# Token tiles, queries and the third layer norm transposed by DMA, half of the softmax denominators inverted on VectorE

**Trace summary.** One profiled execution on the slowest core, in us unless ns is written; L12 is line 12 of the kernel. 1 busy time (PEld: TensorE's weight loads), 2 busy tenths in 40 slices (PEclk: granted clock), 3 DMA queues, 4 the chain that ended last, 5 costly groups with the idle time before them and its releaser, 6 DMA issues.

```text
span 1950.4 us, 29690 instructions; the slowest of 8 cores (1936.2 to 1950.4 us)
## 1 busy us (share of the span) xinstructions
PE 1855.4 (95%) x9815; PEld 928.2 (48%) x10004; DVE 946.6 (49%) x1734; ACT 976.3 (50%) x1237; POOL 501.7 (26%) x724
## 2 busy tenths in 40 slices
PE   4999999999879999999999999999999999999997
PEld 2456666666534444444444444444444444444443
DVE  5786655555416784555555555555552121030316
ACT  3452799999892245666666666666661000000004
POOL 0000333333330003444444444444442000000000
PEclk9999999999999999999999999999999999999999
DMA  9730161110246426555554444444448645555566
GB/s 198 177 120 9 31 114 24 23 23 23 34 78 161 158 70 108 109 109 108 108 108 87 87 87 87 87 87 87 87 87 193 142 76 76 76 76 77 77 136 262
DMA packets 41542, 188.50 MB, mean 97 GB/s; under 512 B 4753, under 2 KB 5137, under 8 KB 33073
## 3 DMA queue, kind: packets, MB, share of 16 engines
q0 software_dynamic: 30592, 121.71, 37.2%
q1 hardware_dynamic: 10802, 64.87, 9.7%
HBM read 285.13 MB, written 23.07 MB: 158 GB/s over the span
## 4 chain that ended last, share of the span: by engine, by line
PE 85%; DMA 4%; ACT 4%; issue 3%; DVE 3%; ACTq 0%; DVEq 0%; POOL 0%; POOLq 0%; SPq 0%
PE ps L825 38%; PE ps L833 20%; PE ps L739 6%; PE ps L681 5%; PE ps L617 4%; PE ps L701 4%; ACT slab L971 3%; PE ps L566 2%; DMA slab<-dsc 2%; PE ps L553 2%; DMA slab<-wk_p 1%; DMA slab<-xb 1%; PE ps L637 1%; PE ps L541 1%; PE ps L775 1%
## 5 line engine op out<-in xcount | busy, mean ns | idle before, releaser
L825 PE MATMUL ps<-slab 128*128 128x512 bf16 x3403 | 746.5, 379 | 9.6 <-ACT slab L1034 6.0
L825 PEld LDWEIGHTS ps<-slab 128*128 128x128 bf16 x3472 | 339.4, 98 | 416.5 <-issue 7.8
L833 PE MATMUL ps<-slab 128*128 128x512 bf16 x2007 | 444.9, 382 | 10.0 <-DVE slab L1275 7.8
L833 PEld LDWEIGHTS ps<-slab 128*128 128x128 bf16 x2048 | 201.3, 98 | 253.4 <-issue 14.9
L1034 ACT COPY slab<-ps 128x512 f32<-128x512 f32 x310 | 181.0, 585 | 260.7 <-PE ps L825 260.6
L971 ACT ACTIVATE slab<-ps 128x1024 bf16<-128x1024 f32 (+1 forms) x288 | 272.2, 975 | 26.7 <-PE ps L681 21.4
L897 ACT ACTIVATE lnt<-mv,epsv 128x1 f32<-128x1 f32 x40 | 11.9, 298 | 508.3 <-DVE negm L1453 435.3
L1026 ACT ACTIVATE slab<-slab,qt 128x2048 bf16<-128x2048 bf16 x124 | 241.5, 1997 | 15.7 <-DMA slab<-wg_p 15.2
L681 PE MATMUL ps<-slab 65*128 65x512 bf16 (+7 forms) x768 | 166.1, 318 | 24.3 <-ACT slab L971 23.9
L457 POOL TENSOR_TENSOR slab<-slab,mask_s 128x128 bf16<-128x128 bf16 (+1 forms) x320 | 120.1, 385 | 263.8 <-ACT slab L971 261.7
L1275 DVE TENSOR_SCALAR slab<-slab 128x2048 bf16<-128x2048 bf16 x68 | 45.2, 691 | 279.2 <-DMA slab<-wd_p 239.6
(11 more groups left out here) (115 smaller groups left out, 1698.0 us busy)
## 6 DMA issues: line engine op xcount, KB each, us to landing
slab<-wg_p POOLq DMA_DIRECT2D x64, 512.0 KB, 7.0
slab<-wu_p POOLq DMA_DIRECT2D x64, 512.0 KB, 6.9
slab<-wd_p POOLq DMA_DIRECT2D x64, 512.0 KB, 5.9
slab<-xb SPq DMA_DIRECT2D x16, 1024.0 KB, 7.3
slab<-wq_p POOLq DMA_DIRECT2D x8, 1024.0 KB, 9.3
slab<-wo_p POOLq DMA_DIRECT2D x4, 2048.0 KB, 27.3
slab<-xown SPq DMA_DIRECT2D x8, 1024.0 KB, 8.2
x2scr<-slab SPq DMA_DIRECT2D x8, 1024.0 KB, 5.4
```

The source lines that it names most:

```text
L825: ins = e.matmul(bank(c, chain_bank(n, name)), weight(n, wn)[:, k * 128:(k + 1) * 128], tokens(tn, k), start=(k == 0 and m not in AFTER), ...
L833: return e.matmul(bank(c, DBANK[tt]), hdown(c, ib)[:, tt * 128:(tt + 1) * 128], c.wd[(hq * 16 + i) % DS][:, ic * 512:(ic + 1) * 512], star ...
```

**Starting point.**

| | before |
|---|---|
| median of 3 | 1950.28 us |
| profiled execution | 1951.97 us |
| its span on the slowest core | 1950.4 us |
| TensorE busy | 1855.4 us (95%) |
| ScalarE busy | 976.3 us (50%) |
| VectorE busy | 946.6 us (49%) |
| GpSimd busy | 501.7 us (26%) |

**Computes.**

```python
x = x + ln(attn(ln(x)))
x = x + ln(ffn(ln(x)))
# attn: q, k, v = x @ wq, x @ wk, x @ wv; rope on q and k; causal softmax(q k^T / 8) v; @ wo
# ffn:  (silu(x @ Wg^T) * (x @ Wu^T)) @ Wd^T,  W = (w - 128) * scale
```

**Change tried.** Token tiles 5 to 15, all queries, and the third layer norm are transposed by DMA, issued from SyncE, from SBUF to SBUF. TensorE's transposes and the copies out of PSUM go with them. The norm of token tiles 5 to 15 is applied by ScalarE and no longer by VectorE, and GpSimd copies a core's own tokens of them out. The loads of the query and output weights are issued at other steps, the first two output weights in four parts. Of each head the denominators of the first 512 queries are inverted by VectorE's reciprocal, those of the second as before.

```diff
 sp_program:
+    def xt(t):
+        e.wait_ge(s.ln_done, t + 1)
+        e.wait_ge(s.v_mm, t - FS + 1)
+        if t >= NK + FS:
+            e.wait_ge(s.own_cp, t - NK - FS + 1)
+        e.dma_start_transpose(out=c.fm[t % FS].rearrange("p (d o) -> p d o", d=16),
+                              in_=c.l1[t % 2]).then_inc(s.xt_in[t % 2], 16)
...
+    for g in range(NG):
+        if g >= 2:
+            e.wait_ge(s.s_mm, 36 * (g - 1))
+        elif g == 0:
+            e.wait_ge(s.own_cp, NX - NK)
+        for hf in range(2):
+            e.wait_ge(s.q_rot, g * 2 + hf + 1)
+            e.dma_start_transpose(out=c.qT128[g % 2][:, hf * 2048:(hf + 1) * 2048].rearrange("p (a t) -> p a t", a=16),
+                                  in_=c.qrot[g][:, hf].rearrange("p h t r -> p (h t r)")).then_inc(s.q_in[hf], 16)
...
+        e.wait_ge(s.l3_done, p + 1)
+        e.dma_start_transpose(out=c.ln3.rearrange("p (d o) -> p d o", d=16)[:, :, p * 128:(p + 1) * 128],
+                              in_=c.l3[p % 2]).then_inc(s.l3_in[p % 2], 16)
 pool_program:
+    def own(t):
+        wait_xt(c, e, t)
+        e.tensor_copy(out=c.xown_t.rearrange("p (d o) -> p d o", d=16)[:, :, t * 64:(t + 1) * 64],
+                      in_=c.fm[t % FS].rearrange("p (d o) -> p d o", d=16)[:, :, 0:64]).then_inc(s.own_cp, 1)
...
-        if g == 3:
-            for k in range(2):
-                e.dma_start(out=c.wo[k], in_=c.wo_p[k]).then_inc(s.wo_inA, 16)
...
+        for g in range(2, NG):
+            if i == 36 * (g - 2) + 2:
                 wq_load(g)
-        if i == q_slot(NG - 1, NP - 1) + 6:
+        for k in range(4):
+            if i == 36 * (k + 2) + 13:
+                wo_part(k)
+        if i == 36 * (NG - 1) + 3:
             wo_load()
 pe_program:
-        if t + 1 < NX:
-            xt_tr(t + 1)
         k_mm(t)
...
         if st == 0:
-            e.wait_ge(s.q_ev, g * 4 + 2)
+            e.wait_ge(s.q_in[0], 16 * (g + 1))
         if st == 2:
-            e.wait_ge(s.q_ev, g * 4 + 4)
+            e.wait_ge(s.q_in[1], 16 * (g + 1))
...
-            for pp in range(4):
-                if i == tr_slot(g, pp):
-                    q_trs(g, pp)
...
-        l3_tr(p - 1)
...
-    e.wait_ge(s.l3_evA, 4)
-    e.wait_ge(s.l3_evB, 4)
+    wait_l3(c, e, 3)
     e.wait_ge(s.o_ev, 31)
     gate_mm(0, 0)
     up_mm(0, 0)
     e.wait_ge(s.o_ev, 32)
     gate_mm(1, 0)
-    l3_tr(NP - 1)
     up_mm(1, 0)
-    e.wait_ge(s.l3_evA, NP)
-    e.wait_ge(s.l3_evB, NP)
+    wait_l3(c, e, NP - 1)
 act_program:
+    def norm(t):
+        k = t % 2
+        rstd(t)
...
+        e.activation(out=c.l1[k], in_=c.xt[t % XS], func=ACT.Identity, bias=c.nmr[:, k:k + 1],
+                     scale=c.rstd[:, k:k + 1]).then_inc(s.ln_done, 1)
...
-        for ch in range(2):
-            h, st = divmod(i - LAG, 9)
-            if i >= LAG and st == (2, 8)[ch]:
-                inv_den(h, ch)
+        h, st = divmod(i - LAG, 9)
+        if i >= LAG and st == 8:
+            inv_den(h, 1)
 dve_program:
-        e.wait_ge(s.den_rdy, 2 * h + ch + 1)
+        if ch == 0:
+            dr = 64 - nr
+            if h >= 1:
+                e.wait_ge(s.att_done, 2 * h - 1)
+            e.wait_ge(s.pv_mm, last_pv(h, 0) + 1)
+            own.inc(e.reciprocal(out=c.rden[nr:nr + 64, 0:512], in_=bank(c, 4)[dr:dr + 64, :]))
+            own.wait()
+        else:
+            e.wait_ge(s.den_rdy, h + 1)
```

More of the change, by code:

```diff
@@ L34 @@
 QSTART = [0, 4, 9, 13, 18, 22, 27, 31]
-TRSLOT = [29, 34, 43, 47]
-TRBANK = [7, 6, 6, 7]
 BOUND = 8
@@ L121 @@
 SEMS = """eye_in ones_in const_in wo_inA wo_inB dsc_in gs_in out_st
-eye_rdy ln_mv ln_rstd ln_done xt_tr xt_ev k_mm v_mm k_rd k_rot v_ev kt_tr kt_ev
-kn_rdy kn_t kn_diag kn_b q_mm q_rd q2_rdy c_rdy q_rot q_tr q_ev
+eye_rdy ln_mv ln_nm ln_rstd ln_nmr ln_done own_cp xt_tr xt_ev k_mm v_mm k_rd k_rot v_ev kt_tr kt_ev
+kn_rdy kn_t kn_diag kn_b q_mm q_rd q2_rdy c_rdy q_rot
 s_mm exp_done mask_done pv_mm den_rdy att_done
-o_mm o_ev o_mv o_rstd x2_add x2_mv x2_rstd l3_done l3_tr l3_evA l3_evB
+o_mm o_ev o_mv o_rstd x2_add x2_mv x2_rstd l3_done
 wz g_mm u_mm silu_done h_done wz_d
@@ L129 @@
 self_dve self_act self_pool""".split()
-GROUPS = [("x_in", XS), ("wk_in", 4), ("wv_in", 4), ("wq_in", 2), ("xo_in", 2), ("x2_st", 2),
+GROUPS = [("x_in", XS), ("wk_in", 4), ("wv_in", 4), ("wq_in", 2), ("q_in", 2), ("xo_in", 2), ("x2_st", 2), ("xt_in", 2), ("l3_in", 2),
           ("x2_in", NP), ("wc_in", 2), ("w_in", WB),
@@ L193, in build_nc @@
         c.qT = [vb((168 + 8 * i) * KB, 4096, 65) for i in range(2)]
+        c.qT128 = [vb((168 + 8 * i) * KB, 4096) for i in range(2)]
         c.p = [vb((184 + 2 * i) * KB, 1024) for i in range(PS)]
@@ L204, in build_nc @@
         c.ksq = vb(194 * KB, 512)
-        c.qrot = vb(198 * KB, 264 * NP)
+        c.qrot = [vb((144 if g < NG - 1 else 152) * KB, 4096).rearrange("p (f h t r) -> p f h t r", f=2, h=4, t=4)
+                  for g in range(NG)]
         c.wo = [vb((56 + 16 * i) * KB, 8192) for i in range(4)]
@@ L287, in bank, with wait_xt, wait_l3 @@
     return c.ps[i // 2][0:parts, (i % 2) * 512:(i % 2 + n) * 512]
+def wait_xt(c, e, t):
+    if t < NK:
+        e.wait_ge(c.s.xt_ev, t + 1)
+    else:
+        e.wait_ge(c.s.xt_in[t % 2], 16 * ((t - NK) // 2 + 1))
+def wait_l3(c, e, p):
+    for k in range(2):
+        e.wait_ge(c.s.l3_in[k], 16 * ((p - k) // 2 + 1))
 def k_bank(t):
@@ L295, in q_bank @@
     return [7, 7, 7, 0, 1, 3, 0, 1][p] if g == 0 else 6 + p % 2
-def tr_bank(g, pp):
-    return 4 + pp % 2 if g == 0 else TRBANK[pp]
 def q_slot(g, p):
     return 36 * (g - 1) - QOFF + QSTART[p]
-def tr_slot(g, pp):
-    return 36 * (g - 1) - QOFF + TRSLOT[pp]
 UNITS = [(0, 0), (1, 0), (0, 1), (1, 1)]
@@ L375, in sp_program @@
             e.dma_start(out=c.mask_s[:], in_=c.mask).then_inc(s.const_in, 16)
-    e.wait_ge(s.q_mm, 7 * NP)
+        if t - XS >= NK:
+            xt(t - XS)
+    for t in range(NX - XS, NX):
+        xt(t)
+    for g in range(NG):
[7 more added lines that the diff above has]
+                                  in_=c.qrot[g][:, hf].rearrange("p h t r -> p (h t r)")).then_inc(s.q_in[hf], 16)
+    for hf in range(2):
+        e.wait_ge(s.q_in[hf], 16 * NG)
     e.dma_start(out=c.xo[0], in_=c.xown[0:128, :]).then_inc(s.xo_in[0], 16)
@@ L431, in pool_program @@
         e.dma_start(out=c.wv[:, k * 2048:(k + 1) * 2048], in_=c.wv_p[k]).then_inc(s.wv_in[k], 16)
-    e.wait_ge(s.ln_done, NK + 2)
     def wq_load(g):
@@ L436, in wq_load, with wo_part @@
         e.dma_start(out=c.wq[g % 2], in_=c.wq_p[g]).then_inc(s.wq_in[g % 2], 16)
-        if g == 3:
-            for k in range(2):
-                e.dma_start(out=c.wo[k], in_=c.wo_p[k]).then_inc(s.wo_inA, 16)
+    def own(t):
+        wait_xt(c, e, t)
+        e.tensor_copy(out=c.xown_t.rearrange("p (d o) -> p d o", d=16)[:, :, t * 64:(t + 1) * 64],
+                      in_=c.fm[t % FS].rearrange("p (d o) -> p d o", d=16)[:, :, 0:64]).then_inc(s.own_cp, 1)
+    for t in range(NK, NX):
+        own(t)
+        if t == 10:
+            wq_load(0)
+    def wo_part(k):
+        cols = slice((k % 2) * 4096, (k % 2 + 1) * 4096)
+        e.dma_start(out=c.wo[k // 2][:, cols], in_=c.wo_p[k // 2, :, cols]).then_inc(s.wo_inA, 16)
     def wo_load():
         e.wait_ge(s.q_mm, NG * NP)
+        e.wait_ge(s.q_in[1], 16 * NG)
         for k in range(2, 4):
@@ L459, in masks @@
         ins.then_inc(s.mask_done, 1)
-    for g in range(3):
-        wq_load(g)
+    wq_load(1)
     e.wait_ge(s.const_in, 80)
@@ L465, in pool_program @@
         masks(i)
-        for g in range(3, NG):
-            if i == q_slot(g - 2, NP - 1) + 6:
+        for g in range(2, NG):
+            if i == 36 * (g - 2) + 2:
                 wq_load(g)
-        if i == q_slot(NG - 1, NP - 1) + 6:
+        for k in range(4):
+            if i == 36 * (k + 2) + 13:
+                wo_part(k)
+        if i == 36 * (NG - 1) + 3:
             wo_load()
@@ L545, in k_mm @@
     def k_mm(t):
-        e.wait_ge(s.xt_ev, t + 1)
+        wait_xt(c, e, t)
         if t >= NK - 1:
@@ L587, in pe_program @@
     for t in range(NK):
-        if t == NK - 1:
-            xt_tr(NK)
         v_mm(t)
@@ L598, in q_mms @@
             if g == 0:
-                e.wait_ge(s.xt_ev, 2 * p + 2)
+                if 2 * p + 1 < NK:
+                    e.wait_ge(s.xt_ev, 2 * p + 2)
+                else:
+                    e.wait_ge(s.own_cp, 2 * p + 2 - NK)
                 if p in (0, 5):
@@ L603, in q_mms @@
                 if p in (3, 4):
-                    e.wait_ge(s.xt_ev, NX)
+                    e.wait_ge(s.xt_ev, NK)
                 if p in (1, 2, 6, 7):
@@ L611, in q_mms @@
                     e.wait_ge(s.kt_ev, NX)
[L612 to L615, removed]
         for dm in range(lo, hi):
@@ L661, in pe_program @@
         q_mms(0, p, 0, 16)
-    q_trs(0, 0)
-    q_trs(0, 1)
     def scores(i):
@@ L680, in scores @@
             for cc, q0, n, off in STEPS[st][b]:
```

(79 more changed lines are left out.)

**After the run.** Run time went down by 1.4%.

The kernel with the change takes 1927.15 us (median), before 1950.24 us, on the same chip: a ratio of 0.9864 with a 95% interval from 0.9815 to 0.9914, so 23 us faster, but by less than 2%. (Of the executions of either kernel, those in which one half of the chip ran at a lower TensorE clock are left out of the ratio.)

What follows compares the result with a forecast made beforehand. The prediction took the kernel as bound by TensorE. Projections 9, attention 20 and third norm 4, less 1 us for starting the attention, made 32 us, from 1950.3 to about 1918 us, 8 in 10 between 1896 and 1952.

Steps and rivals of the forecast that it cites:

- the 9 us of the projections: Token stage before the attention: eleven token tiles of transposes, 9.8 us, leave TensorE, so the projections gain about 9 us.
- the sum of the attention: Attention: 16 us over 330 us plus 4 us in the last head group, 20 us, less about 1 us at its start.
- its way to the other side: Token stage: DMA transposes well over 8 us a tile set the pace, kernel near 1995 us; slower by over 2% 0.13.
- 16 us in the first seven head groups: Attention before the last head group: fewer waits between TensorE and ScalarE, 5 us per 100 over 330 us.
- 4 us in the last: Last head group, no query projection, ScalarE full and TensorE with gaps: a gain of 4 us more.
- 1 us at its start: Start of the attention: a late last DMA transpose costs about 1 us.
- ScalarE's relief only as fewer waits: Attention, per 100 us: TensorE's work falls by 3.8 us, ScalarE's by 9.9; with fewer waits between them, 5 us gained.
- VectorE's room: Attention: VectorE, busy 57.08 of 100 us and giving up the query copies, has room for 32 reciprocals, which were not priced.
- 7 us of transposes less 3 us of a late last tile: Third norm: eight tiles of transposes leave TensorE, 7 us; the last tile's DMA transpose comes late, 3 us back; net 4 us.

**Why the prediction was right on the total and wrong inside.**

**The outcome and its main cause.** The kernel fell from 1950 to 1927 us, by 23 us. The attention gave 21 us of it. In its first seven head groups (334.6 to 317.6 us) the gain needs both cuts: with the denominators put back on ScalarE and every transpose still by DMA they took 334.2 us and the whole kernel 1950.5 us (ratio 0.9999), and with the reciprocal alone in the kernel before they took 338.2 us. Before the change ScalarE and TensorE together held the pace there; relieving one leaves the other. For ScalarE this is shown; for TensorE it is in part argued, since in the run with the reciprocal alone TensorE also waited 11.2 us in 270 us for query copies that came late on VectorE. In the last head group, which has no query projection, ScalarE's relief alone brings the gain: 46.2 us before, 41.5 after, 40.5 with the reciprocal alone (whole kernel 1945.6 us in one execution). The gain is not larger because the token stage gained nothing: two DMA transposes, a load of x and the first query weight load were in flight together and took up to 32 us to land instead of 6 to 10, and TensorE waited 6 to 21 us, by core. With this weight load issued two tiles later, when no load of x is left, the kernel took 1908.0 us in one execution; with it ahead of all transposes 1914.0 us (ratio 0.9817).

**The time and the range.** Forecast were 1918 us, 1896 to 1952, and most likely within 2%; 1927 us lies in it. The gain was put at 32 us and is 23: the 9 us of the projections are missing. That the sum of the attention came out is in part luck, as said below.

**The step that failed: "the projections gain about 9 us".** That stage ended at 200.2 us on average before and at 201.8 us after. The transposes did leave TensorE, and the gain is real where nothing collides: with the weight load ahead of them the attention began at 190.6 us on average, with it two tiles later at 186.1 us. What was left out is the DMA side. The forecast priced each transpose by what it saves on TensorE, and met the DMA only in its way to the other side, as a transpose that always takes well over 8 us. The usual one was harmless, with landings near 8 us; two in eleven were not, at up to 31 us. A look at which transfers each new one would share its time with, above all the weight load that the diff placed at tile 10 of a stage that loads x, would have raised the question. Where nothing collides, the 9 us were about right or too low: 9.6 us with the load ahead of all transposes, 14.1 us with it two tiles later. The Trainium skill ("DMA: Bandwidth & Descriptors", section "Rules for kernel authors") states that a transpose next to ordinary DMAs needs nothing, said of transposes that corrupt each other. For the time, the runs here agree for a transpose with either load (landings of 5 to 10 us), and disagree where both loads were in flight (up to 31.4 us).

**The attention: right in size, wrong in reason.** Forecast was a fall of 16 us in the first seven head groups and 4 us in the last, less 1 us at its start; measured are 17.0 and 4.8 us, and the start cost nothing (27.2 us from the last key matmul to the first score on the slowest core, where it was 28.9). For the last group the reason was right too: ScalarE was full there, and its relief alone brought 5.7 us. For the first seven it was not. The forecast called the kernel bound by TensorE there, which was busy 95.6 of 100 us, and counted ScalarE's relief only as fewer waits, a little over 1 us of its 5 per 100. With ScalarE's work put back, its share was 91.6 (91.4 before) and the seven groups took 334.2 us (334.6 before), although TensorE had fallen to 93.4. So at this place of the attention 91.5 was all that ScalarE reached, and no room: the rest were short gaps in front of its exponentials and inversions, 26.9 us in a stretch of 320 us, and they stayed at 26.9 us when TensorE's transposes went. What sets these gaps no run shows; where no query projection is mixed in, ScalarE reached 94 (18.76 of 20 us). That the 16 us came out is luck, as the sum did not have the condition that both engines be relieved. Had the change been the DMA transposes alone, the same reasoning would have forecast a gain and missed.

**VectorE's room: right.** Busy 57 of 100 us before, it took on 107 us of reciprocals of 3355 ns each, and stands at 80. That held because the copies of the queries out of PSUM went at the same time; with the reciprocals put into the kernel before, where those copies remain, TensorE waited 11.2 us for them in 270 us.

**The third norm: right.** Forecast were 7 us of transposes less 3 us of a late last tile. The output projection fell by 6.3 us, and the first gate and up products, with a wait of 2.3 us for the last transpose, grew by 2.5 us.

**What to carry to other kernels.**

Two engines at 96% and 91% can hold the pace together, as here: ask what the second one's idle time consists of before counting it as room, and if a change relieves both, test each half alone. When a transfer is added to a stage, list what else is in flight at each of its places; here the place of one 1 MB load, moved by two tiles, decided whether that stage gained 14 us (186.1 us from one execution, before 200.2) or nothing (201.8). Compare the cores: the wait that differed from 6 to 21 us between cores running the same program was one for transfers that met, and not one for the order of the instructions.

**What the runs showed of the hardware.**

- A DMA transpose of 512 KB from SBUF to SBUF landed in 4.3 us alone and in about 8 us beside a 1 MB load on the same queue. Where a 1 MB weight load on GpSimd's queue, a load of x and two transposes were in flight together, it landed in up to 31.4 us, and the loads slowed as well (29.2 and 32.4 us). Over 10 us the DMA engines counted as busy and moved 46 GB/s. With one of the three kinds missing this did not occur: transposes with loads of x landed near 8 us, a transpose with the weight load in 5.0 to 7.9 us, and weight loads with loads of x moved 186 GB/s. Two transposes beside the weight load with no load of x were not run, and the runs tell which transfers, not where in the DMA path they block each other.
- During that wait TensorE's granted clock fell on core 1 to 0.50, the level of 1.2 GHz, from 130 to 145 us, after TensorE had stopped by 125 us, and it was back at 1.00, 2.4 GHz, from 150 us on, with work resumed at 145.5 us.
- A transpose occupied SyncE's issuing queue for 5 to 7 us beside a load of x and for 1.9 us (median) in the attention.
- VectorE's reciprocal of 64x512 float32 values from PSUM took 3355 ns, 4.9 times the multiplication of the same size (688 ns).
